# GNN layer with a resident adjacency panel: the first panel taken as two halves of its columns, each through all row tiles

## What was changed

The first panel is loaded as two halves of 256 columns, each through all 40 tiles, in transfers of four half tiles (still 20 transfers of 512 KB; rows of 1 KB where they were of 2 KB). `halves` is a view of `work[:, 0]` in which the half s of tile t lies at place 40 s + t. TensorE adds the `v` of the first half (`add_quads(0, ...)`), one matmul for each tile, even and odd tiles into the two partition halves of the sum; `center` now has D columns and adds those two halves while it centers and turns. `first_wide` then runs the wide products of one half in 8 rounds of 8 matmuls, and the sums of the second half are placed among the rounds of the first. All turns of this panel now stand after the last chunk of `e` on VectorE. In the new order of the panel in SBUF the narrow tiles lie at the end of each half, so the loads of panel 2 into groups 4 to 9 wait for the narrow product of panel 0. The second panel's turns, `turn_v` and `take_narrow(0)` change places, the sums of the second panel wait for `e_centered` chunk by chunk, and `both_steps` starts with 16 turned pairs where it wanted 20, and wants the rest after five rounds.

```diff
@@ -38,8 +38,14 @@
 
     WIDE_AT = 8
     TAKE_AT = 16
+    TAKE_FIRST = 12
 
     EARLY = 4
+    AHEAD = 6
+    QUADS = T // 4
+    QUADS_AHEAD = 3
     JB = W // P
     BLOCKS = W // SQ
 
@@ -52,6 +58,7 @@
 
         def sem(name):
             return ctx.enter_context(nc.semaphore(name))
 
 
         work = sb("work", [P, 2, T, W])
@@ -69,7 +76,7 @@
         ident = sb("ident", [P, P])
 
 
-        center = sb("center", [P, P])
+        center = sb("center", [P, D])
         fold = sb("fold", [P, 2, D])
 
         w_two = sb("w_two", [P, 2, P])
@@ -85,6 +92,7 @@
 
         total, ssq, std, rstd = (stat[:, k, :] for k in range(4))
         hv = h_acc[:].rearrange("p t g r -> p (t g r)")[:, 0:T * D].rearrange("p (t d) -> p t d", d=D)
+        halves = work[:, 0].rearrange("p t w -> p (t w)").rearrange("p (s t w) -> p s t w", s=2, w=W // 2)
         ones = h_acc[:].rearrange("p t g r -> p (t g r)")[:, T * D:T * D + P]
 
         turned = v_rep[:, 0].rearrange("p j d -> p (j d)").rearrange("p (b k r) -> p b k r", b=2, k=4)
@@ -119,7 +127,7 @@
         diag_in = sem("diag_in")
         norm_in = sem("norm_in")
 
-        first_in = [sem(f"first_in{u}") for u in range(PAIRS)]
+        first_in = [sem(f"first_in{u}") for u in range(2 * QUADS)]
         adj_in = [[sem(f"adj_in{b}_{k}") for k in range(GROUPS)] for b in range(2)]
         eps_ready = sem("eps_ready")
         pool_step = sem("pool_step")
@@ -224,8 +232,10 @@
                 sp.dma_start(xr[:, chunk(c), :], tiles_of(x_users, x_items, CHUNK * c, CHUNK)).then_inc(x_in[c], 16)
 
             def load_first(u):
-                sp.dma_start(work[:, 0, 2 * u:2 * u + 2, :],
-                             tiles_of(adj_users, adj_items, 2 * u, 2)[:, :, 0:W]).then_inc(first_in[u], 16)
+                s, q = u // QUADS, u % QUADS
+                sp.dma_start(halves[:, s, 4 * q:4 * q + 4, :],
+                             tiles_of(adj_users, adj_items, 4 * q, 4)[:, :, W // 2 * s:W // 2 * s + W // 2]
+                             ).then_inc(first_in[u], 16)
 
             def load(p, k):
                 sp.dma_start(work[:, p % 2, LOAD * k:LOAD * k + LOAD, :],
@@ -234,12 +244,14 @@
 
             for c in range(CHUNKS):
                 load_x(c)
-            for u in range(PAIRS):
+            for u in range(2 * QUADS):
                 load_first(u)
             for p in range(1, PANELS):
                 for k in range(GROUPS):
                     if p >= 2:
-                        sp.wait_ge(wide_done if k < 2 * WIDE // LOAD else narrow_done, p - 1)
+                        held = 2 * WIDE // LOAD if p > 2 else WIDE // LOAD
+                        sp.wait_ge(wide_done if k < held else narrow_done, p - 1)
                     load(p, k)
 
             for m in range(TAIL):
@@ -260,20 +272,20 @@
             nc.gpsimd.memset(ones, 1.0).then_inc(ones_ready, 1)
             nc.gpsimd.memset(ident[:], 0.0)
             nc.gpsimd.memset(fold[:, 0, :], 0.0)
-            nc.gpsimd.memset(center[:], 0.0).then_inc(pool_step, 1)
+            nc.gpsimd.memset(center[:], -1.0 / D).then_inc(pool_step, 1)
             pool.wait_ge(pool_step, 1)
             nc.gpsimd.affine_select(out=ident[:], in_=ident[:], compare_op=ALU.not_equal, fill=1.0, base=0,
                                     pattern=[[-1, P]], channel_multiplier=1).then_inc(ident_ready, 1)
             nc.gpsimd.affine_select(out=fold[:, 0, :], in_=fold[:, 0, :], compare_op=ALU.not_equal,
                                     fill=1.0, base=0, pattern=[[-1, D]], channel_multiplier=1)
-            nc.gpsimd.memset(center[0:D, 0:D], -1.0 / D).then_inc(pool_step, 1)
+            nc.gpsimd.affine_select(out=center[:], in_=center[:], compare_op=ALU.not_equal, fill=1.0 - 1.0 / D, base=0,
+                                    pattern=[[-1, D]], channel_multiplier=1).then_inc(pool_step, 1)
             pool.wait_ge(pool_step, 2)
-            nc.gpsimd.memset(center[D:P, D:P], -1.0 / D).then_inc(pool_step, 1)
-            pool.wait_ge(pool_step, 3)
             nc.gpsimd.affine_select(out=fold[:, 0, :], in_=fold[:, 0, :], compare_op=ALU.not_equal,
                                     fill=1.0, base=-D, pattern=[[-1, D]], channel_multiplier=1)
-            nc.gpsimd.affine_select(out=center[:], in_=center[:], compare_op=ALU.not_equal, fill=1.0 - 1.0 / D, base=0,
-                                    pattern=[[-1, P]], channel_multiplier=1).then_inc(pool_step, 1)
+            nc.gpsimd.affine_select(out=center[:], in_=center[:], compare_op=ALU.not_equal, fill=1.0 - 1.0 / D, base=-D,
+                                    pattern=[[-1, D]], channel_multiplier=1).then_inc(pool_step, 1)
             def scale_h(c):
                 pool.wait_ge(rstd_ready, c + 1)
                 pool.wait_ge(clipped, c + 1)
@@ -301,7 +313,7 @@
             pool.wait_ge(norm_in, 2 * 16)
             for c in range(CHUNKS):
                 residual(c)
-            pool.wait_ge(pool_step, 4)
+            pool.wait_ge(pool_step, 3)
             nc.gpsimd.tensor_tensor(fold[:, 1, :], fold[:, 0, :], gamma[:], ALU.mult).then_inc(gamma_ready, 1)
 
 
@@ -371,23 +383,25 @@
                     act.wait_ge(w_i_in, 16)
                     nc.scalar.copy(w_two[D:P, 1, D:P], w_two[0:D, 1, 0:D]).then_inc(w_copied, 1)
 
-            def take_first_v():
-                act.wait_ge(pair_added, PAIRS)
-                nc.scalar.copy(v_t[:].rearrange("p j c -> p (j c)"), v_sum[0][:, 0:W // 2]).then_inc(v_taken, 1)
-
-            def moved(rows, s):
-                return v_rep[rows, 0, JB * s:JB * s + JB].rearrange("q (h k) d -> q h k d", h=2)
-
-            def move_first_v():
-                act.wait_ge(v_flipped, 1)
-                blocks = spare[0][:, 0:JB * D].rearrange("q (k h d) -> q h k d", h=2, d=D)
-                nc.scalar.copy(moved(slice(0, P), 0), blocks).then_inc(v_moved, 1)
-                nc.scalar.copy(moved(slice(P // 2, P), 2), blocks[0:P // 2])
-                nc.scalar.copy(moved(slice(0, P // 2), 2), blocks[P // 2:P]).then_inc(v_moved, 1)
+            def take_first_v(half):
+                act.wait_ge(pair_added, QUADS * half + QUADS)
+                at_least(act, v_flipped, half)
+                nc.scalar.copy(v_t[:].rearrange("p j c -> p (j c)"), v_sum[half][:, 0:W // 2]).then_inc(v_taken, 1)
+            def moved(rows, half, s):
+                first = JB * s + JB // 2 * half
+                return v_rep[rows, 0, first:first + JB // 2]
+            def move_first_v(half):
+                act.wait_ge(v_flipped, half + 1)
+                blocks = spare[half][:, 0:JB // 2 * D].rearrange("q (k d) -> q k d", d=D)
+                nc.scalar.copy(moved(slice(0, P), half, 0), blocks).then_inc(v_moved, 1)
+                nc.scalar.copy(moved(slice(P // 2, P), half, 2), blocks[0:P // 2])
+                nc.scalar.copy(moved(slice(0, P // 2), half, 2), blocks[P // 2:P]).then_inc(v_moved, 1)
                 for s in (1, 3):
                     for q in range(G):
                         g = (q + s) % G
-                        last = nc.scalar.copy(moved(slice(SQ * g, SQ * g + SQ), s), blocks[SQ * q:SQ * q + SQ])
+                        last = nc.scalar.copy(moved(slice(SQ * g, SQ * g + SQ), half, s), blocks[SQ * q:SQ * q + SQ])
                     last.then_inc(v_moved, 1)
 
 
@@ -414,8 +428,9 @@
                         last = nc.scalar.copy(rows, blocks)
                 last.then_inc(v_ready, 1)
 
-            take_first_v()
-            move_first_v()
+            for half in range(2):
+                take_first_v(half)
+                move_first_v(half)
             for p in range(1, PANELS):
                 if p > 1:
                     keep_v(p)
@@ -495,7 +510,7 @@
                 at_least(dve, v_pooled, G * (p - 1))
                 rows = v_t[:].rearrange("p j c -> p (j c)")
                 if p == 1:
-                    dve.wait_ge(v_flipped, 1)
+                    dve.wait_ge(v_flipped, 2)
                     nc.vector.transpose(rows, v_sum[1][:, 0:W // 2]).then_inc(v_turned, 1)
                 else:
                     dve.wait_ge(v_kept, p - 1)
@@ -550,14 +565,12 @@
             inverse(2)
             take_product(2)
             var(3)
-            turn(0, 0, 1)
+            var(4)
             inverse(3)
             take_product(3)
-            var(4)
-            turn(0, 1, 4)
             inverse(4)
             take_product(4)
-            turn(0, 4, PAIRS)
+            turn(0, 0, PAIRS)
             for c in range(CHUNKS):
                 center_e(c)
 
@@ -565,15 +578,17 @@
             take_wide(0)
             for p in range(1, PANELS - 1):
                 if p == 1:
-                    turn(p, 0, TAKE_AT)
+                    turn(p, 0, TAKE_FIRST)
+                    turn_v(p)
+                    turn(p, TAKE_FIRST, WIDE)
+                    take_narrow(0)
+                    turn(p, WIDE, PAIRS)
                 else:
                     turn(p, 0, WIDE_AT)
```

(69 more changed lines are left out.)

## What the kernel has to compute

```python
h = maximum(layernorm(x), 0)                       # x: [5120, 64]
u = par_u[0]*par_u[1] * (diag_u[:, None]*h[:2048] @ W_u) + h[:2048]
i = par_i[0]*par_i[1] * (diag_i[:, None]*h[2048:] @ W_i) + h[2048:]
e = concatenate([u, i])
s = adj @ (adj.T @ e)                              # both products use the same adj
out = layernorm(s) * ln_gamma + ln_beta + h
y = x + out
```

## Baseline

| what | value |
|---|---|
| time, median of 3 runs | 384.85 us (384.59 to 384.94) |
| the profiled execution's own time | 385.09 us |
| span of that execution in the trace | 383.3 us |
| granted TensorE clock, mean | 0.998 |
| TensorE (PE) busy | 368.1 us, 96% |
| VectorE (DVE) busy | 287.8 us, 75% |
| ScalarE (ACT) busy | 65.4 us, 17% |
| GpSimd (POOL) busy | 54.5 us, 14% |
| sums of `v`, line 706, 1600 matmuls of 256 columns | 177.3 us |
| wide products, line 737, 2304 matmuls of 512 columns | 140.5 us |
| transposes, line 490, 200 of 128x1024 | 227.5 us, 1204 ns each |
| DMA, 40 slices of 9.6 us | 381 to 390 GB/s in slices 2 to 9, 283 GB/s mean |

### One profiled run, no edit

The page is one execution under the profiler, slowest core; times in us unless marked ns, Lnnn a source line. Parts: engine busy times, 40 slices in busy tenths (PEclk is TensorE's granted clock), DMA queues, the critical chain, the costliest instruction groups (busy, mean ns, idle before and its releaser), DMA issues.

```text
span 383.3 us, 12472 instructions
## 1 busy us (share of the span) xinstructions
PE 368.1 (96%) x5794; PEld 225.1 (59%) x5794; DVE 287.8 (75%) x341; ACT 65.4 (17%) x161; POOL 54.5 (14%) x86
## 2 busy tenths in 40 slices
PE   4997999999999999999999999999999999999993
PEld 4663456655565665556555656665565556456982
DVE  6999969992798199549917981995499279849756
ACT  5510400220050005002200400050013005001121
POOL 4756700100010001001000100010010001001055
PEclk9999999999999999999999999999999999999999
DMA  7999999992699399939965993999299669920012
GB/s 253 390 385 381 387 386 387 385 386 110 214 388 386 116 347 387 363 105 391 386 226 210 386 385 122 323 387 379 87 392 387 247 222 387 385 108 2 3 45 97
DMA packets 55747, 108.39 MB, mean 283 GB/s; under 512 B 2544, under 2 KB 3824, under 8 KB 55696
## 3 DMA queue, kind: packets, MB, share of 16 engines
q1 hardware_dynamic: 54832, 107.22, 76.8%
q10 hardware_dynamic: 736, 0.32, 0.3%
q0 software_dynamic: 128, 0.07, 0.1%
HBM read 106.29 MB, written 1.31 MB: 281 GB/s over the span
## 4 chain that ended last, share of the span: by engine, by line
PE 88%; SPq 6%; DMA 3%; DVE 1%; ACT 1%; issue 0%; DVEq 0%
PE rest_sum L706 41%; PE h_sum L737 33%; PE rest_sum L755 6%; SPq L227 5%; DMA work<-adj_dram 3%; PE h_sum L755 2%; PE rest_sum L802 2%; PE h_sum L802 2%; SPq L224 1%; PE rest_sum L813 0%; DVE xr L654 0%; DVE fin L608 0%; PE h_sum L884 0%; PE rest_sum L859 0%; DVE fin L640 0%
## 5 line engine op out<-in xcount | busy, mean ns | idle before, releaser
L490 DVE STREAM_TRANSPOSE work<-work 128x1024 f32<-128x1024 f32 x200 | 227.5, 1204 | 17.5 <-PE rest_sum L706 17.5
L706 PE MATMUL rest_sum<-work,e 128*64 128x256 f32 x1600 | 177.3, 380 | 1.8 <-DMA work<-adj_dram 1.8
L706 PEld LDWEIGHTS rest_sum<-work,e 128*64 128x64 f32 x1600 | 113.1, 137 | 67.6 <-issue 8.7
L737 PE MATMUL h_sum<-work,v_rep 32*64 32x512 f32 x2304 | 140.5, 589 | 0.6 <-ACT v_rep L384 0.6
L737 PEld LDWEIGHTS h_sum<-work,v_rep 32*64 32x64 f32 x2304 | 57.2, 132 | 44.6 <-issue 37.2
L317 POOL COPY v_rep<-v_t 32x256 f32<-32x256 f32 x36 | 14.4, 399 | 294.5 <-DVE v_t L504 264.6
L409 ACT COPY v_rep<-v_t 32x256 f32<-32x256 f32 x68 | 27.4, 404 | 159.1 <-DVE v_t L504 127.0
L529 DVE TENSOR_TENSOR h_acc<-rest_sum,h_acc 128x256 f32<-128x256 f32 x28 | 9.9, 416 | 50.4 <-PE rest_sum L755 50.4
L755 PE MATMUL rest_sum<-work,v_rep 32*64 32x256 f32 x896 | 38.7, 375 | 0.0
L755 PEld LDWEIGHTS rest_sum<-work,v_rep 32*64 32x64 f32 x896 | 21.9, 132 | 25.8 <-issue 25.2
L399 ACT COPY v_first<-rest_sum 128x256 f32<-128x256 f32 x8 | 3.0, 372 | 109.0 <-issue 108.0
(11 more groups left out here) (89 smaller groups left out, 136.0 us busy)
## 6 DMA issues: line engine op xcount, KB each, us to landing
work<-adj_dram SPq DMA_DIRECT2D x90, 1024.0 KB, 14.4
work<-adj_dram SPq DMA_DIRECT2D x20, 512.0 KB, 12.0
xr<-x_dram SPq DMA_DIRECT2D x5, 256.0 KB, 4.7
out_dram<-xr SPq DMA_DIRECT2D x8, 128.0 KB, 1.9
out_dram<-xr ACTq DMA_DIRECT2D x2, 128.0 KB, 1.8
gamma<-L_gnn_ln_gamma_dram POOLq DMA_DIRECT2D x1, 32.0 KB, 5.4
beta<-L_gnn_ln_beta_dram POOLq DMA_DIRECT2D x1, 32.0 KB, 5.5
w_two<-L_gnn_W_u_dram ACTq DMA_DIRECT2D x1, 16.0 KB, 3.3
```

Source lines behind the costliest of these rows:

```text
L490: nc.vector.transpose(pair, pair).then_inc(pair_turned, 1)
L706: last = nc.tensor.matmul(part[D * h:D * h + D], e[:, t, :], work[:, p % 2, t, W // 2 * h:W // 2 * h + W // 2], start=t in (0, 2 * split), ...
L737: last = nc.tensor.matmul(h_sum[g][D * h:D * h + D, 0:WIDE * SQ].rearrange("d (b t r) -> d b t r", b=2, r=SQ), block_of(p, g, j), wide_row ...
```

## On the chip

The edit hardly moved the run time (-0.35%).

| what | before | changed |
|---|---|---|
| median, 15 runs each | 385.19 us (384.19 to 386.70) | 383.83 us (383.41 to 384.65) |
| ratio of changed to before, 95% interval | | 0.9965 [0.9954, 0.9976] |
| span of the profiled execution | 383.3 us | 382.7 us |
| start of the first wide products | 38.97 us | 30.61 us |
| start of the second panel's sums (the handover) | 52.96 us | 51.76 us |

The change makes the kernel faster by 0.35%, about 1.35 us. The wide products start 8.4 us earlier, but only 1.2 us of that is left at the handover, because the sums of the second half now stand among them.

A forecast was written before the change was run, and what follows sets the result against it. The first panel's load bounded the kernel before, VectorE would replace it; the handover would come 1.6 us earlier, at 51.4 us, and small order effects might cost 0.2 us or gain it: 384.85 - 1.7 = 383.1 us, range 381.6 to 385.4.

The forecast's parts named there:

- The first panel's load bounds the kernel there: Before the handover: the first panel's loading bounds the kernel before; its last transfer ends at 36.1 us.
- The handover is kept to the end: After the second panel's sums start: TensorE hardly waits, so an earlier handover, 1.6 us, was expected to last to the end.
- VectorE has taken the last product of `e` at 20.9 us, and ends its eighth turn at 30.6 us: VectorE at the front: last product at 20.9 us, where it was 24.38; eight turns at 1.21 us until 30.6 us.
- The eighteenth turn ends near 43 us, before the second half's rounds ask for it: VectorE in the first panel: its eighteen turns end near 43 us, before the second half asks for them.
- From the rounds to the handover 20.8 us: TensorE after 30.6 us: rounds 5.2 us, sums 6.1, two rounds and flip 2.5, eight rounds 7.0; handover at 51.4 us.
- VectorE replaces the load as the limit: First panel: VectorE becomes the limit in place of the load, as all turns start after the last product of e.
- Rows of 1 KB load 7% slower, the last quad lands near 38 us, TensorE asks for it near 41: First panel's load: 339 against 364 GB/s per full DMA share, 7% slower; last quad near 38 us, asked for near 41.
- The way to the other side, 60% of the rate and 394 us: First panel's load at 60% of the rate: last quad near 54 us, handover beyond 62 us, kernel about 394 us; slower 0.13.

## Review

### Why the prediction was right

It said 383.1 us (381.6 to 385.4), 1.7 us faster; the kernel takes 383.83 us, 1.35 us faster. Half of the 0.7 us between the two is the starting point: the kernel before had a median of 385.19 us in this comparison, where the prediction started from 384.85 us. The main cause of the gain is that wide rounds of the first half fill TensorE while the second half of the panel loads. With all sums of the second half put ahead of the rounds, and nothing else changed, the handover (the moment at which TensorE starts the second panel's sums) came at 54.67 us where the changed kernel has it at 51.76 us, and the time was 386.91 us for 383.83 us: the overlap is worth 2.9 us at the handover and 3.1 us in the time, more than the whole gain. The gain is what is left of three terms, read from the traces at the handover (a quad is one transfer of four half tiles; the flip is the multiplication of `v` with `center`):

| term | us | from |
|---|---|---|
| load in halves ends later | +2.7 | last quad 38.85 us in halves, 36.11 us before |
| copy and flip of `v` hidden | -1.0 | last landing to handover 15.82 us in halves without overlap, 16.85 us before |
| rounds run under the load | -2.9 | handover 51.76 us with them, 54.67 us without |
| sum | -1.2 | handover 51.76 us, before 52.96 us |

Point by point:

- *The first panel's load bounds the kernel there.* Right. When the kernel before loaded the same panel in rows of 1 KB, its last sums started 3.5 us later and it took 3.5 us more (388.56 us beside 385.09 us). That variant had no overlap to absorb the slower load.
- *The handover is kept to the end.* Right as a sum, and partly by luck. From the handover to the product with panel 1 it is 28.12 us before and 28.11 us changed, and from there to the product with panel 7 210.61 and 210.59 us. But from the product with panel 1 to that with panel 2 it is 35.50 to 35.56 us in all four traces that load in halves, and 34.79 us in both that keep the old order, 0.7 us more; from panel 4 to panel 5 it is 34.90 to 35.03 us for 35.70 us, 0.7 us less. The prediction had neither, and they cancel. The change also reorders work behind the handover, which was not measured alone, so their cause stays open. Over whole executions the time moved by +1.8 us and +3.5 us in the two slower variants, whose handovers moved by +1.7 and +3.7 us, and by -1.35 us for -1.2 us in the changed kernel. Behind the handover the trace of the changed kernel has no wait of TensorE for a transfer, so the later loads of panel 2 cost it none.
- *VectorE has taken the last product of `e` at 20.9 us, and ends its eighth turn at 30.6 us.* It was 21.52 and 30.57 us, and two errors cancel by luck: the product was 0.6 us later (0.4 us of it the later start of the profiled execution), and a turn was put at 1.21 us where the row shows one each 1.13 us (16 in 18.13 us before, 8 in 9.04 us after). Turns in front do delay it: with four of them put back the kernel took 384.90 us, 1.1 us more.
- *The eighteenth turn ends near 43 us, before the second half's rounds ask for it.* Right. VectorE waits 0.89 us for sums of the second half and then has a row of seven turns:

```profile
37.08 8.00 DVE L505 STREAM_TRANSPOSE work<-work 128x1024 f32<-128x1024 f32 x7 [0.89 <-PE rest_sum L708]
```

The eighteenth is the fifth of them and ends near 42.8 us, and the second half's rounds start near 44.7 us (estimates from the length of this row and from nine rounds in 7.91 us).
- *From the rounds to the handover 20.8 us.* 21.15 us (51.76 - 30.61). Six rounds took 5.41 us for 5.2, and seven blocks of sums 6.19 us for 6.1. This 0.35 us is the miss at the handover, 51.76 us for 51.4 us.
- *VectorE replaces the load as the limit.* Right for the changed kernel, in which TensorE waits 0.84 us for VectorE's eighth turn, but incomplete: the load limits nearly as early. With a fourth block of sums put ahead of the rounds to fill the wait for VectorE, the block had to wait for its quad until 30.74 us, and the time stayed at 383.84 us. VectorE's eighth turn and the load bind within 0.2 to 0.4 us of each other.
- *Rows of 1 KB load 7% slower, the last quad lands near 38 us, TensorE asks for it near 41.* This term was too small. The loss is 9% (346 GB/s for 382, in the same window) and the last quad lands near 38.9 us (seen where TensorE waits for it). The 7% compared stores and loads at full DMA share (339 and 364 GB/s); the loads of 1 KB rows give only 315 GB/s by that measure (346 at a share of 1.10). In the changed kernel TensorE asks for it at about 41.3 us (36.02 + six sevenths of 6.19), so 2.5 us of slack are left of the 3 that were forecast. The slower load costs nothing as long as that holds, and everything when the overlap is taken away.
- *The way to the other side, 60% of the rate and 394 us.* It did not come: the rate is 91% (346 for 382 GB/s).

The Trainium skill, "DMA: Bandwidth & Descriptors", section "Why small descriptors are slow (HBM only)", states a fixed overhead of about 3 bus cycles for each packet, whose bytes move 32 in a cycle. By that, rows of 1 KB would need 35/32 and rows of 2 KB 67/64 of the pure time, 4.5% apart (an estimate from that page). The traces show 10% (382 for 346 GB/s), and the measurement decides.

### What to carry to other kernels

Cutting a load into column halves lets dependent work start earlier, but it shortens the rows that are moved. Here the load ended 2.7 us later by it, and the split paid only because other work was placed under the load; without that work under it the kernel took 386.91 us, a loss of 1.8 us. Before filling a wait with more work from the front, look up when the data of that work lands: the wait that is named may be only 0.2 to 0.4 us ahead of the next one. Count a gain of an earlier start by the idle time that it takes from the engine that bounds the kernel (2.9 to 1.3 us), not by how much earlier the work starts (8.4 us). That count holds only while the engine's busy time stays, too: up to the handover TensorE was busy for 44.49 us before and 44.24 us in the changed kernel, but for 45.35 us without the overlap, where seven of the ten blocks of the second half's sums were held up by the load one by one; there the handover came 1.7 us later for only 0.6 us more of such waits.

### What was not expected of the hardware

- Rows of 1 KB from DRAM load at 344 to 349 GB/s, rows of 2 KB at 382 to 387 GB/s, at a DMA share of 1.10 and 1.05 (windows of 8 to 24 us with the load running throughout).
- After a wait of TensorE of 2.1 us, in the kernel with four turns put back in front, the granted clock fell from 1.00 to 0.50 (1.2 GHz), within 1 us after TensorE had taken up its sums again, for about 3 us and came back. It did not fall after the 0.84 us wait of the changed kernel. The Trainium skill, "TensorE: Matmul & The Clock Gate", section "Part 1: The HAM clock gate (the "warmup" mystery)", names 1.2 and 2.4 GHz as the two levels and how busy the array has been as what picks one. The trace agrees on the levels (0.50 and 1.00).
- A small operation of VectorE with two inputs in SBUF, 128x8, took 1.24 us in the changed kernel (19.56 to 20.80 us), where its equal before took 0.17 us. It overlapped an addition on GpSimd (19.51 to 20.77 us) and ended with it. The Trainium skill, "SBUF — State Buffer", section "SBUF: two separate sides", states that a VectorE operation with two SBUF inputs and a GpSimd operation that reads SBUF share a port pair, and that the one that comes second waits for the whole instruction. This agrees with the trace. It cost little: the product that VectorE takes next was ready at 20.57 us, and was taken at 20.83 us.
- The product with panel 1 and the sums behind it take 0.8 us longer in the changed kernel (79.87 to 115.42 us, 35.55 us, where they took 34.79 us before), and those with panels 4 and 5 less; the sum up to panel 7 is the same. The three variants of the changed kernel show the longer product with panel 1 and the shorter one with panel 4 too, and the kernel before with rows of 1 KB shows neither, so they are not the chance of one execution. Their cause is not shown.
